# First products of the last MLP's second unit moved between the last transposes of the state-space layer, with the other engines' order changed to match

**Profiler page.** One profiled execution on the slowest core, in us unless ns is written; L12 is line 12 of the kernel. 1 busy time (PEld: TensorE's weight loads), 2 busy tenths in 40 slices (PEclk: granted clock), 3 DMA queues, 4 the chain that ended last, 5 costly groups with the idle time before them and its releaser, 6 DMA issues.

```text
span 1241.1 us, 20824 instructions
## 1 busy us (share of the span) xinstructions
PE 1192.6 (96%) x7176; PEld 1021.2 (82%) x7176; DVE 823.9 (66%) x1535; ACT 614.0 (49%) x1241; POOL 445.8 (36%) x578
## 2 busy tenths in 40 slices
PE   5899999999999999999999999999998999999996
PEld 5778788888888888888777888878877788888886
DVE  4786744435344544535459888888873998898997
ACT  3443323233232323323368999988984544444442
POOL 0354300000000000000046888888884333443434
PEclk9999999999999999999999999999999999999998
DMA  5222100101010010100000111110110101111101
GB/s 187 85 84 92 35 1 1 35 1 34 1 34 1 1 34 0 51 0 17 1 13 23 38 52 52 51 30 32 40 51 26 35 1 35 34 34 34 34 17 35
DMA packets 30969, 42.21 MB, mean 34 GB/s; under 512 B 2560, under 2 KB 23040, under 8 KB 30784
## 3 DMA queue, kind: packets, MB, share of 16 engines
q1 hardware_dynamic: 30912, 41.45, 10.2%
HBM read 27.94 MB, written 12.58 MB: 33 GB/s over the span
## 4 chain that ended last, share of the span: by engine, by line
PE 83%; DVE 9%; ACT 4%; issue 2%; DMA 0%; POOL 0%; POOLq 0%; DVEq 0%; ACTq 0%; SPq 0%; PEldq 0%
PE bank L48 25%; PE bank L50 23%; PE bank L49 23%; PE bank L1938 2%; PE bank L1919 2%; PE bank L1929 1%; PE bank L1901 1%; PE bank L1867 1%; DVE mag L1160 1%; PE bank L1909 1%; DVE beats L1522 1%; PE bank L1822 1%; ACT hh L787 1%; DVE hb L1236 1%; DVE dab L1539 1%
## 5 line engine op out<-in xcount | busy, mean ns | idle before, releaser
L1236 DVE TENSOR_TENSOR hb<-gl,bank 128x512 f32<-128x512 f32 x128 | 87.8, 686 | 203.0 <-PE bank L50 198.0
L787 ACT ACTIVATE hh<-hb 128x512 fp32r<-128x512 f32 x128 | 80.9, 632 | 182.6 <-DVE hb L1236 182.6
L826 ACT ACTIVATE gl<-bank 128x512 f32<-128x512 f32 x128 | 76.4, 597 | 181.0 <-PE bank L50 180.8
L1199 DVE TENSOR_TENSOR hl<-hb,hh 128x512 fp32r<-128x512 f32 x128 | 96.0, 750 | 84.5 <-ACT hh L787 84.5
L765 POOL TENSOR_TENSOR dhl<-dab,dhh 128x512 fp32r<-128x512 f32 x64 | 97.3, 1543 | 134.2 <-ACT dhh L787 134.2
L573 POOL TENSOR_TENSOR veb<-mvb,eps 128x4 f32<-128x4 f32 x8 | 1.6, 199 | 317.4 <-DVE mvb L1216 317.4
L48 PE MATMUL bank<-xt_l,w_h 128*128 128x512 f32 x256 | 103.8, 406 | 3.2 <-DVE dh L1503 2.7
L48 PE MATMUL bank<-at_l,w_hi_a 128*128 128x512 f32 x256 | 103.3, 404 | 0.5 <-PE bank L50 0.3
L50 PE MATMUL bank<-xt_h,w_h 128*128 128x512 f32 x256 | 101.6, 397 | 0.0
L50 PE MATMUL bank<-at_h,w_hi_b 128*128 128x512 f32 x256 | 101.5, 396 | 0.0
L50 PE MATMUL bank<-at_h,w_hi_a 128*128 128x512 f32 x256 | 101.4, 396 | 0.0
(11 more groups left out here) (252 smaller groups left out, 3583.5 us busy)
## 6 DMA issues: line engine op xcount, KB each, us to landing
xg<-x_scratch SPq DMA_DIRECT2D x16, 512.0 KB, 4.0
xall<-in_x SPq DMA_DIRECT2D x8, 512.0 KB, 7.4
xg<-in_xt SPq DMA_DIRECT2D x8, 512.0 KB, 4.8
x_scratch<-rows_out SPq DMA_DIRECT2D x8, 512.0 KB, 3.2
x_scratch<-rows_out SPq DMA_DIRECT2D x16, 256.0 KB, 2.2
out<-rows_out SPq DMA_DIRECT2D x7, 512.0 KB, 3.2
wq<-in_codes SPq DMA_DIRECT2D x12, 256.0 KB, 2.7
sc<-in_scales SPq DMA_DIRECT2D x12, 256.0 KB, 3.0
```

The lines of the kernel that those rows point to most:

```text
L787: return act.activation(dst, src, ACT.Copy)
L826: act.activation(gl[:, n % 2], ps_gate[n % 2][:], ACT.Gelu_apprx_tanh).then_inc(s_gelu, 1)
L1199: return dve.tensor_tensor(dst, src, hi.bitcast(F32), ALU.subtract)
L1236: dve.tensor_tensor(hb[:, n % 2], gl[:, n % 2], ps_up[n % 2][:], ALU.mult).then_inc(s_h, 1)
```

**Old kernel.**

| what | value |
|---|---|
| median of 3 runs | 1245.98 us (1243.43 to 1246.51) |
| profiled execution: time, span | 1243.21 us, 1241.1 us |
| busy: TensorE, VectorE, ScalarE, GpSimd | 1192.6, 823.9, 614.0, 445.8 us (96%, 66%, 49%, 36%) |
| chain that ended last | PE 83%, DVE 9%, ACT 4% |
| granted TensorE clock, mean of the span | 0.99 |
| granted clock from 954 to 958 us, and from 1227 to 1230.3 us | 0.58, 0.50 |

**Reference program.**

```python
x = layernorm(x + L0_attn(x))
x = layernorm(x + L0_ffn(x))        # gelu(gate) * up, down; width 2048
x = layernorm(x + L1_attn(x))       # in_proj, conv of 4 taps, softplus(dt), chunked scan, gated rms norm, out_proj
x = layernorm(x + L1_ffn(x))        # below, width 1024

def L1_ffn(x):
    h = silu(x @ w_gate) * (x @ w_up)
    h = sparsify_2to4(h)            # of every four, the two largest by absolute value stay
    return h @ w_down

# in L1_attn: the chunk states that the scan ends with
Y, _final = ssd_minimal_discrete(x_scaled, A_dt, Bm, Cm, CHUNK)   # _final is not used
```

**Change tried.** Unit 1's first gate product goes ahead of the last tile's transposes of the state-space layer, its first up product behind them. VectorE does the fourth gated product of unit 0 inside the last step, and the last tile's residual sum and row statistics inside unit 1 (r = 1), behind the comparisons of unit 0. ScalarE normalises the last two row tiles inside unit 1 (r = 1) and so takes the absolutes of unit 0 sooner. The last chunk's weighted B, its state product and its state are not formed any more (nothing reads them). In the last group of the first MLP VectorE adds the time step's bias one piece sooner. In the last unit VectorE does the low part of piece 0, between the second and the third kept piece; GpSimd does the other three.

```diff
--- before.py
+++ after.py
@@ -384,6 +384,7 @@
         d_sel = sem("kept_ready")
         d_hi = sem("kept_hi_ready")
         d_lo = sem("kept_lo_ready")
+        d_lo_last = sem("last_unit_first_lo_ready")
         d_down = sem("mlp1_down_done")
         d_y = sem("mlp1_sum_ready")
         d_ln = sem("ln4_stats")
@@ -759,8 +760,8 @@
 
             pool.wait_ge(c_x3, NT * GROUPS)
 
-            def unit(m, mb):
-                for r in range(RANK):
+            def unit(m, mb, first=0):
+                for r in range(first, RANK):
                     pool.wait_ge(d_hi, RANK * m + r + 1)
                     pool.tensor_tensor(dhl[:, mb, r], dab[:, mb, r], dhh[:, mb, r].bitcast(F32),
                                        ALU.subtract).then_inc(d_lo, 1)
@@ -771,7 +772,7 @@
                 inv_std(g - 2, mv, ve, rstd, d_ln, d_lnr)
                 unit(MB * g - 1, 1)
                 unit(MB * g, 0)
-            unit(MB * GROUPS - 1, 1)
+            unit(MB * GROUPS - 1, 1, 1)
             inv_std(GROUPS - 2, mv, ve, rstd, d_ln, d_lnr)
             for half in range(2):
                 two = slice(2 * half, 2 * half + 2)
@@ -1092,8 +1093,6 @@
 
             for_groups(step)(act)
             g_hi(NT * GROUPS - 1, 1)
-            ln3_apply(NT * GROUPS - 2, NT - 2)
-            ln3_apply(NT * GROUPS - 1, NT - 1)
 
 
             def keep_x3(g):
@@ -1115,6 +1114,9 @@
 
                 for r in range(RANK):
                     silu1(m, r, ps_gate[r % 2], r % 2)
+                    if isinstance(m, int) and m == 1 and r == 1:
+                        ln3_apply(NT * GROUPS - 2, NT - 2)
+                        ln3_apply(NT * GROUPS - 1, NT - 1)
                     if front is not None and r == RANK - 1:
                         x3_hi(front)
                     if back and r > 1:
@@ -1133,7 +1135,7 @@
                 unit(MB * g + 1, 1, g, True, old, None if last else g + 1)
 
 
-            act.wait_ge(c_x3, NT * GROUPS)
+            act.wait_ge(c_w1l, GROUPS)
             for r in range(RANK):
                 act.wait_ge(d_mul, r + 1)
                 act.activation(dab[:, 0, r], dh[:, 0, r], ACT.Abs).then_inc(d_abs, 1)
@@ -1285,7 +1287,7 @@
                         for k in range(KT):
                             dve.wait_ge(c_xth, k + 1)
                             lo_part(xt_l[:, k], early(k)[:], xt_h[:, k]).then_inc(c_xtl, 1)
-                    if not more and n == DT_AT + 2:
+                    if not more and n == DT_AT + 1:
                         dt_bias_added(0)
                     if not more and XBC_AT < n <= XBC_AT + XB:
                         conv(0, 0, n - XBC_AT - 1, in_xc=n - XBC_AT - 1 < HEADS, in_early=True)
@@ -1462,7 +1464,8 @@
                 cb_mask(k + 3)
                 if nxt:
                     dt_one_plus(n)
-                b_weighted(k + 3, 3, 1)
+                if nxt:
+                    b_weighted(k + 3, 3, 1)
                 g_lo(k, 0)
                 if nxt:
                     conv(n, nb, 0)
@@ -1487,9 +1490,12 @@
                 g_lo(k + 2, 0)
                 rows_stats(k, 0)
                 rows_stats(k + 1, 1)
+                if not nxt:
+                    gated1(0, 0, RANK - 1, bank[1])
                 add_out(s, b, k + 2, 2, 0)
                 rows_stats(k + 2, 2)
-                new_state(s, b, k + 3, 3)
+                if nxt:
+                    new_state(s, b, k + 3, 3)
 
             dve.wait_ge(c_small, 96)
             group(GROUPS - 1, True, False)
@@ -1504,10 +1510,7 @@
 
             for_groups(step)(dve)
             last = NT * GROUPS - 1
-            gated1(0, 0, RANK - 1, bank[1])
             g_lo(last, 1)
-            add_out(GROUPS - 1, 1, last, NT - 1, 1)
-            rows_stats(last, NT - 1)
 
 
 
@@ -1584,6 +1587,9 @@
                             normalise(done)
                     if back:
                         sparsify(m - 1, 1 - mb, r)
+                    if isinstance(m, int) and m == 1 and r == 1:
+                        add_out(GROUPS - 1, 1, last, NT - 1, 1)
+                        rows_stats(last, NT - 1)
                     gated1(m, mb, r, ps_up[r % 2])
                     if front is not None and r == RANK - 1:
                         x3_lo(front)
@@ -1597,6 +1603,9 @@
             unit(MB * GROUPS - 2, 0, True, done=GROUPS - 3)
             unit(MB * GROUPS - 1, 1, True)
             for r in range(RANK):
+                if r == RANK - 1:
+                    dve.wait_ge(d_hi, RANK * (MB * GROUPS - 1) + 1)
+                    lo_part(dhl[:, 1, 0], dab[:, 1, 0], dhh[:, 1, 0]).then_inc(d_lo_last, 1)
                 sparsify(MB * GROUPS - 1, 1, r)
             add_x3(GROUPS - 2)
             out_stats(GROUPS - 2)
@@ -1885,6 +1894,8 @@
 
             def gate_and_up(m, mb, r, g, gate, up):
                 for which, ps, s_ in ((0, gate, d_gate), (1, up, d_up)):
+                    if ps is None:
+                        continue
                     for k in range(KT):
                         if which == 0 and mb == 0 and r == 0:
                             pe.wait_ge(d_tl, KT * g + k + 1)
@@ -2021,7 +2032,7 @@
                     decay_sums(n)
                     pe.wait_ge(c_silu, XB * (n + 1))
                     x_token_major(k + 4, nb, 0)
-                state_add(k + 3, 1)
+                    state_add(k + 3, 1)
 
             pe.wait_ge(c_wch, 9)
             group(GROUPS - 1, True, False)
@@ -2038,14 +2049,21 @@
             decay_sums(0)
             pe.wait_ge(c_ct0, 1)
             for_groups(step)(pe)
+            pe.wait_ge(d_mul, RANK)
+            gate_and_up(1, 1, 0, 0, ps_gate[0], None)
             g_transpose(NT * GROUPS - 1, 1)
+            gate_and_up(1, 1, 0, 0, None, ps_up[0])
             out_proj(NT * GROUPS - 1, 1)
 
 
 
             def down1(m, mb, r, g):
                 last = isinstance(g, int) and g == GROUPS - 1
-                pe.wait_ge(d_lo, RANK * m + r + 1)
+                if isinstance(m, int) and m == MB * GROUPS - 1:
+                    pe.wait_ge(d_lo_last, 1)
+                    pe.wait_ge(d_lo, RANK * m + r)
+                else:
+                    pe.wait_ge(d_lo, RANK * m + r + 1)
                 if last and mb == 0 and r == 0:
                     pe.wait_ge(d_tl, KT * GROUPS)
                 elif mb == 0 and r == 0:
@@ -2063,21 +2081,20 @@
             def unit(m, mb, g, downs=range(RANK), front=None):
 
                 m_is_1 = isinstance(m, int) and m == 1
-                for r in range(RANK):
-
-                    pe.wait_ge(d_mul, RANK if m_is_1 and r == 0 else RANK * m + r - 1)
+                for r in range(1 if m_is_1 else 0, RANK):
+
+                    pe.wait_ge(d_mul, RANK * m + r - 1)
                     gate_and_up(m, mb, r, g, ps_gate[r % 2], ps_up[r % 2])
 
                     if m_is_1 and r == RANK - 1:
                         pe.wait_ge(c_y3, NT * GROUPS + 1)
-                        pe.wait_ge(c_st, NT * GROUPS + 1)
+                        pe.wait_ge(c_st, NT * GROUPS)
                     if front is not None and r == (RANK - 1 if m_is_1 else 1):
                         x3_transpose(front, ps_t)
                     if r in downs:
                         down1(m - 2, mb, r, g - 1)
 
 
-            pe.wait_ge(c_bw, NT * GROUPS + 1)
             pe.wait_ge(c_yo, NT * GROUPS + 1)
             pe.wait_ge(c_xtk, NT * GROUPS + 1)
             unit(1, 1, 0, downs=(), front=1)
```

**Predicted.** TensorE, busy for 96% of the span, was taken to bound the kernel, so only its waits and half-rate stretches could be won back. 2.5 + 0.8 + 1.0 = 4.3 us faster gave 1241.5 us, range 1236.5 to 1244.0.

**Outcome.** Run time stayed within half a per cent, down by 0.46%.

With the change the kernel takes 1239.92 us (median of 5 runs, 1239.2 to 1241.01), against 1245.98 us (5 runs beside it, 1243.43 to 1247.44): ratio 0.9954, 95% interval 0.9940 to 0.9969, faster by 3.9 to 7.5 us. The profiled execution after took 1240.9 us with a span of 1239.2 us.

The account below looks back on a forecast made before the run.

Parts of the forecast that it names:

- bias: First MLP: time-step bias added one step sooner, removing TensorE's single wait for it, about 2.5 us gained.
- turn: Turn into the last MLP: filled idle time and earlier absolutes, against a later store and load; net about 0.8 us gained.
- end: Kernel's end: VectorE does the low part in about 0.7 us instead of GpSimd's 2.2; gain limited to about 1.0 us.
- the first mechanism: Time-step bias: TensorE's input is there a step earlier and nothing else ends that wait, so about 2.5 us go.
- the half-rate stretch behind the wait: Turn into the last MLP: behind TensorE's idle time of about 5 us, slower clock gives back some 1.4 us.
- up to 6 us more: Turn into the last MLP: extra gain if the next tokens' load does not hold the transposes; no chance given.

**Why the prediction was right, and where a term was not.**

The main cause of the measured gain is the time step's bias, added one piece sooner. With that line moved alone the kernel took 0.9973 of the time before (2.0 to 4.6 us less); with the whole change but that line put back it took 0.9995 (0.9984 to 1.0006), no measurable gain.

**The forecast.** 1241.5 us, 4.3 us faster, as a sum of 2.5 us (bias), 0.8 us (turn) and 1.0 us (end). Measured: 1239.92 us, 0.9954 of before. Direction, range and the first mechanism were right; the sum's make-up was not, and that the total came so near is in part luck: two of its three terms measured nothing clear of noise, the bias by itself came out at 3.4 us (2.0 to 4.6) where 2.5 had been put, and the kernel before ran slower beside the whole change than beside the experiments (below).

**The bias, 2.5 us, was slightly too small.** The prediction took TensorE's one wait for the bias, 2.5 us, as the whole gain. The trace gives 2.83 us (8.42 to 5.59 us between two gated products): between the starts of the product ahead of the wait and the one behind it lay 2.93 us (607.84 and 610.77), now 0.23 us (608.59 and 608.82), which is 2.70 us, and the first product behind a wait is 0.1 us longer than the others (0.50 against 0.39 us). Nothing else took the wait's place, as forecast.

**The turn, 0.8 us, was near nothing: 0.06 us in the traces of before and after, 0.4 us on average over the traces of seven kernels; alone it measured 0.9997 (0.9988 to 1.0006).** The prediction let the transposes of the next tokens start 2.2 us sooner and took off 1.4 us for a stretch at half rate (a granted clock of 0.50) behind TensorE's longer wait. The mechanism was forecast: filling TensorE's idle time around the last transposes of the state-space layer brings little when the next tokens are not there. The last row tile's sum moved behind the comparisons, so its normalised rows were stored later (961.16 us of the span), and SyncE issues the load of the next tokens only when this store has landed (963.36). Before, the load was issued at 962.98, right behind ScalarE's copy of group 0's tokens, and by the median of 4.0 us it had landed near 967, well ahead of the transposes at 971.53; the change took that copy out of the way and put the store in its place. TensorE waited 5.6 us for the load; about 5 had been said. The transposes began 4.06 us sooner on the clock of the span, 2.1 us when the 1.93 us already won at unit 0's fourth product are taken off; 2.2 had been said. The term that was too small is the half-rate stretch behind the wait. From the transposes to unit 2's first product it took 7.45 us (967.47 to 974.92) instead of 5.38 (971.53 to 976.91), so 2.1 us were given back where 1.4 had been put. The gain is small although TensorE has eight products fewer here, those of the last state, which took 0.66 us before:

```profile
950.12 0.66 PE L1929 MATMUL bank<-xsd,bw 128*64 128x128 f32 x8
```

That the load behind the store is the cause was shown by issuing the load ahead of the store: the wait and the half-rate stretch went, and the kernel took 1234.46 us, 0.9920 of before, with the stretch from unit 0's fourth piece to unit 2 at 25.28 instead of 31.13 us. The prediction had said that up to 6 us more are gained if the load does not hold the transposes; this is what that run measured (5.5 us between the medians, 4.2 us between the ratios). What it won is the wait: behind the transposes it still took 7.37 us at full clock, since the down products then waited 1.6 us for GpSimd's first low part.

**The end, 1.0 us, was 0.0; alone it measured 1.0000 (0.9991 to 1.0009).** The prediction had VectorE make the last unit's first low part in 0.7 us where GpSimd took 2.2, and left 1.0 us of gain for VectorE's later normalising. TensorE did start its last products 1.5 us sooner (2.3 us of wait instead of 3.8). The term that failed is what VectorE pays for it: its own 0.7 us was counted, the time in which GpSimd's next low part blocks it was not. Before, VectorE made the four kept pieces in one go and added the residual of the last group but one (group 6) from 1224.99 (timeline of VectorE and GpSimd):

```profile
1222.58 2.49 DVE L1539 SCALAR_TENSOR_TENSOR dab<-rank,dh 128x512 f32<-128x512 bf16 x4
...
1224.07 5.84 POOL L765 TENSOR_TENSOR dhl<-dab,dhh 128x512 fp32r<-128x512 f32 x4 [7.43 <-ACT dhh L787]
1224.99 1.41 DVE L1563 TENSOR_TENSOR rows_out<-bank,res 128x256 f32<-128x256 f32 x4
...
1231.19 1.38 DVE L1572 TENSOR_SCALAR rows_out<-rows_out,mv,rstd 128x256 f32<-128x256 f32 x4 [2.81 <-POOL rstd L575]
1233.08 0.76 DVE L1609 TENSOR_TENSOR xg<-bank,res 128x256 f32<-128x256 f32 x2 [0.51 <-PE bank L50]
```

After, the low part takes 0.69 us plus 0.16 us of wait, and the third and fourth pieces take 2.41 us for two, because GpSimd's low part of the second piece (1.28 us) runs just then:

```profile
1222.13 0.69 DVE L1201 TENSOR_TENSOR dhl<-dab,dhh 128x512 fp32r<-128x512 f32 x1 [0.16 <-ACT dhh L788]
1222.74 2.41 DVE L1542 SCALAR_TENSOR_TENSOR dab<-rank,dh 128x512 f32<-128x512 bf16 x2
1225.07 1.41 DVE L1566 TENSOR_TENSOR rows_out<-bank,res 128x256 f32<-128x256 f32 x4
...
1229.85 1.38 DVE L1575 TENSOR_SCALAR rows_out<-rows_out,mv,rstd 128x256 f32<-128x256 f32 x4 [1.40 <-POOL rstd L576]
...
1222.72 1.28 POOL L766 TENSOR_TENSOR dhl<-dab,dhh 128x512 fp32r<-128x512 f32 x1 [7.96 <-ACT dhh L788]
```

The whole span is 1.90 us ahead there, yet the residual starts 0.08 us later: VectorE lost 1.98 us (0.85 for the low part and its wait, 1.13 blocked). The Trainium skill, "SBUF — State Buffer", section "Who interferes with whom", calls the port pair that VectorE and GpSimd share an exclusive lock. The trace agrees: two selections that take 1.28 us alone took 2.41 us, 1.13 us longer, beside one GpSimd instruction of 1.28 us. Before, it was GpSimd that lost: its first low part began while VectorE's selections ran (four in 2.49 us, no slower than alone), and took 2.14 us of the 5.84 in the row above.

Of the 1.98 us VectorE got 1.41 back: GpSimd, with one low part less, had group 6's scale ready sooner, and VectorE's wait for it fell from 2.81 to 1.40 us. The rest used up the 0.51 us that VectorE had waited for TensorE's last products before the last sums. As an estimate from these rows, 0.51 + 1.41 - 0.85 = 1.07 us would have been left without the blocking, about the 1.0 us of the prediction; the 1.13 us of blocking take it. VectorE then came to the last sums straight from group 6's normalising at 1231.15, where TensorE's last product had begun at 1229.54. With the normalising put behind the sums these started 1.46 us sooner against the pieces before them, but the program did not end sooner (0.9966 of before, against 0.9954 for the whole change): the two last stores of 256 KB took 3.1 us to land instead of 2.1. So the end has a second limit in its stores; why they landed later, no run took apart.

**What stays open.** The parts alone sum to 3.4 + 0.4 + 0 = 3.8 us (ratios times 1244.5), the whole change measured 5.7 us. The intervals overlap (3.9 to 7.5 for the whole, 2.0 to 4.6 for the bias), and the kernel before was slower in the five runs beside the whole change (1245.98) than in the 24 and 17 beside the experiments (1244.51 and 1244.57); against the median of these the whole change is 4.6 us faster. Turn and end without the bias gave 0.9995, so no large gain hides in their combination. The parts of the turn (the moved products, the other engines' orders, the state that is not formed any more) were not tried apart.

**What to carry to other kernels.**

Before filling an engine's idle time, follow the next input that the engine needs back to its DMA: here products moved into a gap of 1.8 us gained next to nothing while the load behind it waited for a store that the same change had made later, and issuing that load ahead of the store gave some 4 to 5.5 us. A small operation that frees a tile for the bottleneck engine can be the best line of a large change: one wait of 2.5 us, with nothing else ending late behind it. Work moved from GpSimd to VectorE can be paid on VectorE twice: here by 0.85 us for the work and its wait, and by 1.13 us by which VectorE's selections ran longer beside what was left on GpSimd.

**What the hardware showed beyond expectation.**

Waits of like length did not cost the same clock, and not even the same wait did from one kernel's trace to the next. Before, TensorE's wait of 2.5 us at 608 us was followed by a granted clock of 1.00, and its 2.3 us at 962 us by 0.56 for 3.6 us. In the traces of two kernels with the same instructions at this second place (the bias alone moved, the end alone changed) the wait was 2.8 and 2.5 us, and 1.00 followed. At the end, 3.8 us of wait were followed by 0.50 from 1227 to 1230.3 us, 2.3 us after the change by 1.00; with the last sums ahead of group 6's normalising the same wait of 2.3 us was followed by 0.50 for 3.2 us. The two levels are 2.4 and 1.2 GHz; which of the shorter waits is followed by the lower one could not be told beforehand from its length, and a forecast of a removed wait should carry the stretch behind it as a chance of its own.

Nor is a stretch at the lower clock always paid. Where it was missing behind the wait at 962 us, TensorE waited 1.0 us for GpSimd's first low part a little later instead, and from unit 0's fourth piece to unit 2 it took 31.67 and 31.45 us, not less than the 31.19 us with it.
